# One product instruction per group, its rest on even groups, and three copies moved from VectorE to ScalarE

### Which function is being tuned?

```python
def _cin_layer(X0, Xi, W, b):
    H = W.shape[0]
    F0_, Fi = (X0.shape[1], Xi.shape[1])
    Wr = W.reshape(H, F0_, Fi)
    return jnp.einsum('hjk,bjd,bkd->bhd', Wr, X0, Xi) + b[None, :, None]
X0 = embedded_features        # 1024 x 39 x 16
Xi = X0
res = []
for W, b in Ws:               # 128 x (39*39), 128 x (39*128), 128 x (39*128)
    Xi = _cin_layer(X0, Xi, W, b)
    res.append(Xi.sum(axis=2))
...
h = jnp.concatenate([z, dense_ctx], axis=1)
h = jnp.maximum(h @ W_top1 + b_top1, 0.0)
h = jnp.maximum(h @ W_top2 + b_top2, 0.0)
y = h @ W_top3
```

### What was edited?

The six products of a group come from one instruction with two broadcast operands, where two made three each. The rest's product has a tile of its own, `rest_z`, its own semaphore, and is made in even groups, for the pair that follows, between the group's products and its second chunk; before, it was made in odd groups, for a pair four groups ahead. `z_high` now waits for it. `z_top[:, 0]` is made by ScalarE at the end of group 14 in place of VectorE in group 15, and the two copies of x from PSUM to `x_bd` by ScalarE at the end of groups 6 and 11.

```diff
@@ -158,7 +158,8 @@
         x_bd = sb("x_bd", [P, GPT, F])
 
         x_lay = sb("x_lay", [P, 2, LAYS, QC])
-        z = sb("z", [P, 2, KT + 1, PAIR * P])
+        z = sb("z", [P, 2, KT, PAIR * P])
+        rest_z = sb("rest_z", [REST, PAIR * P])
         z_rest = sb("z_rest", [REST_ROWS, PAIR * P], F32R)
         x1_hi = sb("x1_hi", [P, 4 * P], F32R)
         x1_lo = sb("x1_lo", [P, 4 * P], F32R)
...
@@ -320,6 +322,7 @@
 
 
                 wait(sp, s_z, t, GPT, QG * (q - 1))
+                wait(sp, s_rest_z, t, PPT, QG // PAIR * (q - 1))
                 if q == 0:
 
                     wait(sp, s_xf, t, XF, XF)
@@ -458,11 +461,10 @@
 
             def z_high(t, pair):
 
-                wait(act, s_z, t, GPT, PAIR * pair + PAIR)
+                wait(act, s_rest_z, t, PPT, pair + 1)
                 wait(act, s_cin0, t, PPT, pair)
-                rest = z[0:REST, pair % 2, KT, :]
-                nc.scalar.copy(z_rest[HI:HI + REST, :], rest)
-                nc.scalar.copy(z_rest[HI_AGAIN:HI_AGAIN + REST, :], rest).then_inc(s_zhi, 1)
+                nc.scalar.copy(z_rest[HI:HI + REST, :], rest_z[:, :])
+                nc.scalar.copy(z_rest[HI_AGAIN:HI_AGAIN + REST, :], rest_z[:, :]).then_inc(s_zhi, 1)
 
             def g_copy(t, i):
                 wait(act, s_g, t, GPT, i + 1)
@@ -485,6 +487,23 @@
                                                y_act[(AC * i + m) % ACT_BANKS][:, k * H:(k + 1) * H], ACT.Copy,
                                                scale=x_bd[:, i, j:j + 1])
                 ins.then_inc(s_scaled, 1)
+
+            def res0_copy(t):
+
+                wait(act, s_res0, t, PPT, PPT)
+                wait(act, s_h1p, t, 1, 0)
+                nc.scalar.activation(z_top[:, 0, :], res0[:, :], ACT.Identity, bias=b0_16[:, 0:1]).then_inc(s_ztop0, 1)
+
+            def x_bd_copy(t, half):
+
+                wait(act, s_xt, t, 2, 1 + half)
+                g0 = half * GPT // 2
+                wait(act, s_scaled, t, GPT * AC, AC * (g0 - GPT // 2))
+                wait(act, s_steps, t, GPT * STEPS, STEPS * (g0 - GPT // 2))
+                for n in range(2):
+                    wait(act, s_diag[n], t, 16 * GB * QUARTERS // 2, 16 * GB * (half - 1))
+                nc.scalar.copy(x_bd[:, g0:g0 + GPT // 2, :],
+                               misc[:, 0:GPT // 2 * F].rearrange("p (g f) -> p g f", f=F)).then_inc(s_xbd, 1)
 
             def res1_copy(t):
 
@@ -550,6 +569,12 @@
                                 g_copy(t, i - 2)
                             elif not first:
                                 g_copy(t - 1, GPT - 2 + i)
+                    if i == X_BD_PLACES[1] and not first:
+                        x_bd_copy(t, 1)
+                    if i == X_BD_PLACES[0] and not last:
+                        x_bd_copy(t + 1, 0)
+                    if i == GPT - 2:
+                        res0_copy(t)
                     if not first:
                         if i == 3:
                             relu1(t - 1)
@@ -590,15 +615,11 @@
 
         @block.vector
         def _(dve):
-            def x_bd_copy(t, half, bank=misc):
-
-                wait(dve, s_xt, t, 2, 1 + half)
+            def x_bd_first(half):
+
+                dve.wait_ge(s_xt, 1 + half)
                 g0 = half * GPT // 2
-                wait(dve, s_scaled, t, GPT * AC, AC * (g0 - GPT // 2))
-                wait(dve, s_steps, t, GPT * STEPS, STEPS * (g0 - GPT // 2))
-                for n in range(2):
-                    wait(dve, s_diag[n], t, 16 * GB * QUARTERS // 2, 16 * GB * (half - 1))
-                src = bank[:, 0:GPT // 2 * F].rearrange("p (g f) -> p g f", f=F)
+                src = two_banks[half][:, 0:GPT // 2 * F].rearrange("p (g f) -> p g f", f=F)
                 nc.vector.tensor_copy(x_bd[:, g0:g0 + GPT // 2, :], src).then_inc(s_xbd, 1)
 
             def wrap():
@@ -615,19 +636,25 @@
                 cols = slice(i % QG * P, (i % QG + 1) * P)
                 lay = x_lay[:, q % 2, :, cols]
                 to = z[:, i // PAIR % 2, :, i % PAIR * P:(i % PAIR + 1) * P]
-                if i % PAIR == PAIR - 1:
-                    both = slice((i % QG - 1) * P, (i % QG + 1) * P)
-                    nc.vector.tensor_tensor(z[0:REST, i // PAIR % 2, KT, :], x_lay[0:REST, q % 2, NA + NB, both],
-                                            x_lay[0:REST, q % 2, NA + NB + 1, both], ALU.mult)
-                nc.vector.tensor_tensor(to[:, 0:NB, :], lay[:, 0, :].unsqueeze(1).broadcast_to([P, NB, P]),
-                                        lay[:, NA:NA + NB, :], ALU.mult)
-                nc.vector.tensor_tensor(to[:, NB:KT, :], lay[:, 1, :].unsqueeze(1).broadcast_to([P, NB, P]),
-                                        lay[:, NA:NA + NB, :], ALU.mult).then_inc(s_z, 1)
+                nc.vector.tensor_tensor(to[:, 0:KT, :].rearrange("r (m n) c -> r m n c", m=NA),
+                                        lay[:, 0:NA, :].unsqueeze(2).broadcast_to([P, NA, NB, P]),
+                                        lay[:, NA:NA + NB, :].unsqueeze(1).broadcast_to([P, NA, NB, P]),
+                                        ALU.mult).then_inc(s_z, 1)
+
+            def rest_products(t, pair):
+
+                i = PAIR * pair
+                q = i // QG
+                wait(dve, s_lay[q % 2], t, 16 * LAYOUTS * QUARTERS // 2, 16 * LAYOUTS * (q // 2 + q % 2))
+                wait(dve, s_zlo, t, PPT, pair - 1)
+                both = slice(i % QG * P, (i % QG + PAIR) * P)
+                nc.vector.tensor_tensor(rest_z[:, :], x_lay[0:REST, q % 2, NA + NB, both],
+                                        x_lay[0:REST, q % 2, NA + NB + 1, both], ALU.mult).then_inc(s_rest_z, 1)
 
             def z_low(t, pair):
 
                 wait(dve, s_zhi, t, PPT, pair + 1)
-                nc.vector.tensor_tensor(z_rest[LO:LO + REST, :], z[0:REST, pair % 2, KT, :],
+                nc.vector.tensor_tensor(z_rest[LO:LO + REST, :], rest_z[:, :],
                                         z_rest[HI:HI + REST, :].bitcast(F32), ALU.subtract).then_inc(s_zlo, 1)
 
             def res0_sum(t, pair):
@@ -681,6 +708,8 @@
                         multiply_add(*before, 0)
                     if not (last and i + ZLEAD >= GPT):
                         products(t, i + ZLEAD)
+                    if i % PAIR == 0 and not (last and i + PAIR >= GPT):
+                        rest_products(t, i // PAIR + 1)
                     if before:
                         multiply_add(*before, 1)
                         multiply_add(*before, 2)
@@ -688,22 +717,12 @@
                         x1_low(t, (i + 1) // PAIR)
                     if i % PAIR == 0 and not (last and i + PAIR >= GPT):
                         z_low(t, i // PAIR + 1)
-                    if i == GPT - 1:
-
-                        wait(dve, s_res0, t, PPT, PPT)
-                        wait(dve, s_h1p, t, 1, 0)
-                        nc.vector.tensor_scalar(z_top[:, 0, :], res0[:, :], b0_16[:, 0:1], None,
-                                                ALU.add).then_inc(s_ztop0, 1)
                     if i % PAIR == PAIR - 1 and not (last and i + 1 >= GPT):
                         res0_sum(t, (i + 1) // PAIR)
                     if before:
                         multiply_add(*before, 3)
                         multiply_add(*before, 4)
                         x2_sum(*before)
-                    if i == X_BD_PLACES[1] and not first:
-                        x_bd_copy(t, 1)
-                    if i == X_BD_PLACES[0] and not last:
-                        x_bd_copy(t + 1, 0)
 
             nc.vector.memset(z_rest[:, :].bitcast(F32), 0.0).then_inc(s_zero, 1)
             nc.vector.memset(wt1_dense[:, :], 0.0).then_inc(s_pad, 1)
@@ -740,12 +759,14 @@
 
                 dve.wait_ge(s_first_act, 2 if i == 0 else 4)
                 dve.wait_ge(s_first_dve, 2 if i == 0 else 3)
+                if i == 0:
+                    rest_products(0, 0)
                 products(0, i)
                 products(0, i + 1)
                 if i == 0:
                     z_low(0, 0)
                     for half in range(2):
-                        x_bd_copy(0, half, two_banks[half])
+                        x_bd_first(half)
                 else:
                     x1_low(0, 0)
                     res0_sum(0, 0)
```

More of the change, by code:

```diff
@@ L232, in dlrm_cin_kernel @@
         s_zero = sem("z_rest_cleared")
+        s_rest_z = sem("rest_z_made")
         s_zhi = sem("z_rest_high_made")
```

### What did one profiled run look like?

How to read it: one execution, slowest core, us unless ns; L and a number is a source line. 1 busy time by engine, 2 the same in 40 slices (tenths; PEclk the granted TensorE clock), 3 DMA queues, 4 the chain that set the end, 5 groups by cost and what they waited for, 6 DMA issues and landing times.

```text
span 1381.1 us, 23106 instructions
## 1 busy us (share of the span) xinstructions
PE 1293.5 (94%) x6196; PEld 1051.0 (76%) x6196; DVE 1187.3 (86%) x3131; ACT 891.5 (65%) x2962; POOL 1041.2 (75%) x850
## 2 busy tenths in 40 slices
PE   0689999999999999999999999999999999999998
PEld 0567777887778777887778877787778877788776
DVE  2269999699987999789996899969997899978994
ACT  1157766577766776567775777657775677757773
POOL 7778899678876788677886788857886778845662
PEclk9889999999999999999999999999999999999999
DMA  7121221022111121112210221112211122101000
GB/s 229 30 65 47 39 72 48 21 38 61 46 46 43 29 60 38 39 43 56 58 38 22 46 61 46 45 38 34 55 38 44 43 53 57 37 18 39 6 1 1
DMA packets 100718, 63.18 MB, mean 46 GB/s; under 512 B 71852, under 2 KB 78264, under 8 KB 99933
## 3 DMA queue, kind: packets, MB, share of 16 engines
q1 hardware_dynamic: 89900, 58.95, 16.2%
q0 software_dynamic: 10688, 2.76, 2.6%
HBM read 13.92 MB, written 2.24 MB: 12 GB/s over the span
## 4 chain that ended last, share of the span: by engine, by line
DVE 39%; PE 36%; POOL 13%; issue 10%; ACT 1%; DMA 0%; DVEq 0%; POOLq 0%; ACTq 0%
DVE parts L666 22%; PE y_act L807 11%; PE y_dve L807 10%; POOL parts L412 8%; DVE z L624 5%; DVE z L622 5%; PE misc L841 5%; PE cin L798 4%; POOL emb_first L399 3%; POOL emb L399 2%; DVE x L674 2%; PE g_ps L831 2%; DVE z_rest L630 2%; PE misc L852 1%; DVE z L620 1%
## 5 line engine op out<-in xcount | busy, mean ns | idle before, releaser
L484 ACT ACTIVATE scaled<-y_act,x_bd 128x128 f32<-128x128 f32 x2560 | 723.6, 374 | 398.9 <-PE y_act L807 376.2
L666 DVE SCALAR_TENSOR_TENSOR parts<-y_dve,x_bd,parts 128x128 f32<-128x128 f32 x2432 | 664.1, 338 | 110.5 <-PE y_dve L807 99.8
L412 POOL TENSOR_TENSOR parts<-parts,scaled 128x512 f32<-128x512 f32 x384 | 548.1, 1427 | 128.3 <-ACT scaled L484 105.8
L807 PE MATMUL y_act<-w_hi,x_hi 128*128 128x512 f32 x640 | 328.2, 513 | 12.2 <-DVE x_lo L649 10.5
L399 POOL DMA_INDIRECT emb<-in_tbl,ids_tile x295 | 290.3, 984 | 51.1 <-POOL parts L412 24.1
L807 PE MATMUL y_dve<-w_hi,x_hi 128*128 128x512 f32 (+1 forms) x640 | 269.8, 422 | 23.5 <-DVE parts L666 22.9
L412 POOL TENSOR_TENSOR parts<-scaled 128x512 f32<-128x512 f32 x128 | 164.8, 1287 | 121.5 <-DVE x L674 76.1
L807 PE MATMUL y_act<-w_lo,x_hi 128*128 128x512 f32 x640 | 252.6, 395 | 0.0
L807 PE MATMUL y_act<-w_hi,x_lo 128*128 128x512 f32 x640 | 252.4, 394 | 0.0
L807 PE MATMUL y_dve<-w_hi,x_lo 128*128 128x512 f32 (+1 forms) x640 | 244.2, 382 | 0.0
L807 PE MATMUL y_dve<-w_lo,x_hi 128*128 128x512 f32 (+1 forms) x640 | 243.4, 380 | 0.0
(11 more groups left out here) (102 smaller groups left out, 924.5 us busy)
## 6 DMA issues: line engine op xcount, KB each, us to landing
x_lay<-x_f SPq DMA_DIRECT2D x465, 78.0 KB
emb<-in_tbl,ids_tile POOLq DMA_INDIRECT x295
x_diag<-x_bd SPq DMA_DIRECT2D x256, 9.8 KB
x_lay<-x_f SPq DMA_DIRECT2D x155, 22.0 KB
g_sb<-in_w_t SPq DMA_DIRECT2D x1, 2496.0 KB, 16.3
w<-in_w_t SPq DMA_DIRECT2D x1, 2496.0 KB, 22.0
x_lay<-x_f SPq DMA_DIRECT2D x62, 36.0 KB
turned<-emb SPq DMA_DIRECT2D x7, 312.0 KB, 5.2
```

The source lines that it names most:

```text
L412: nc.gpsimd.tensor_tensor(out_, a, b, ALU.add).then_inc(s_pool, 1)
L484: ins = nc.scalar.activation(to[:, k * H:(k + 1) * H], y_act[(AC * i + m) % ACT_BANKS][:, k * H:(k + 1) * H], ACT.Copy, scale=x_bd[:, i, j ...
L666: nc.vector.scalar_tensor_tensor(out=acc, in0=bank[:, k * H:(k + 1) * H], scalar=x_bd[:, i, j:j + 1], in1=acc, op0=ALU.mult, op1=ALU.add). ...
L807: ins = nc.tensor.matmul(bank[:, 0:hi - lo], x[:, i % 4 * P:(i % 4 + 1) * P], w[:, lo:hi], start=(p == 0), stop=(p == 2))
```

### What were the times without the change?

| what | value |
|---|---|
| time, median of 3 runs | 1381.64 us (1381.25 to 1383.27) |
| the profiled execution: time, span | 1383.57 us, 1381.1 us |
| busy: TensorE, VectorE, ScalarE, GpSimd | 1293.5 (94%), 1187.3 (86%), 891.5 (65%), 1041.2 us (75%) |
| chain that ended last | VectorE 39%, TensorE 36%, GpSimd 13%, issue 10% |
| ScalarE idle before its scalings, for TensorE | 376.2 us |
| VectorE idle before its steps, for TensorE | 99.8 us |
| granted TensorE clock, mean | 0.994 of full speed |
| start of a tile's wait-ended VectorE steps, and of the next tile's | 577.00 and 738.63 us: 161.6 us per tile |
| VectorE, start of three groups | 707.63, 717.49 and 726.60 us |

### What did the forecast say?

TensorE bounds layer 2 and the tower, VectorE the other eleven or twelve groups per tile. Of 7 us saved per tile about 4 reach the end: 8 x 4 = 32 us, hence 1350 us, range 1334 to 1376.

### Did it help?

Change in run time: +0.9%.

The changed kernel takes 1393.85 us (median of 4 runs, 1393.04 to 1397.94), beside 1382.29 us for the kernel before: ratio 1.009, interval [1.0068, 1.0111]. It is 11.6 us slower. The profiled execution took 1397.94 us and spans 1396.0 us, so it is the slowest of the four, 4 us over the median.

A forecast was written before the change was run, and what follows sets the result against it.

The forecast's parts named there:

- the 7 us per tile to be saved: VectorE's forecast saving: near 5 us from merged products in twelve groups, 2.2 us from z_top 0 and two x_bd copies.
- ScalarE would stall there for 1.5 to 2.5 us, then work on: At z_high in even groups: ScalarE waits for the same group's rest product, then does two scalings.
- sum unchanged: Moving the rest's product shifts 0.68 us of VectorE from odd to even groups, with the same total.
- one instruction meets at most one such wait: Merged product on VectorE: one turn-taking wait for GpSimd at most, so 1.5 us in place of 1.9 per group.
- The prediction's example product: Second of a group's two products, from 719.26, said to end when GpSimd's addition of 719.07 to 720.49 has ended.
- The way to the other side: Strongest case against a gain: GpSimd's addition between merged and rest products, ScalarE stalled over 3 us, 1400 us; slower 0.10.

The follow-up runs named there:

- the late order: Changed kernel, rest's product still in even groups, with z_high behind ScalarE's fifth scaling and z_low behind VectorE's x2 sum: 1356.13 us.

### Why was the prediction wrong?

The prediction said 1350 us, 32 us faster; measured were 1393.85 us, 11.6 us slower. It had read rightly where the limits lie: the four groups with the end of layer 2 and the tower take 45.9 us per tile in both kernels with TensorE busy all of it, and in the other twelve VectorE is busy 111.1 of 115.8 us. (That is 9.65 us per group on average and not 9.1: the starts that it went by give 9.86 and 9.11 us.) It had also seen that ScalarE would now wait for a product made in the same group. It put the wrong price on this wait, and on the merge. The gap between forecast and result is 44 us: the rest's new place is 21.6 us of it. Without it the kernel took 1373.23 us, a gain of 10 where 32 us were forecast; the merge, which stood for 5 of the 7 us per tile to be saved, gave 1.5 us in all when put alone into the kernel before.

**Main cause: the rest's product in its new place.** Put alone into the kernel before, this move made it 27.1 us slower (1410.33 us against 1383.22); taken alone out of the changed kernel, it gave 21.6 us (1373.23 us, 10.0 us under before). So that the place is the cause is shown. How it costs is shown in part; two things are seen. The high part of the rest, on ScalarE, stands between a group's third and fourth scaling, and now waits for a product that VectorE makes in the same group, behind the group's products: 168.9 us in 56 waits, 3.0 us each. With the product made early enough, still in even groups, ScalarE waited 2.4 us in all and the time fell to 1381.37 us, 13.5 us better. With the two casts of the high part and the low part's subtraction moved behind the work that others wait for, the rest's place in even groups cost 9.6 us and no longer 21.6 (27.5 us under before with it, 37.1 without). Both put some 12 to 13.5 us on the wait, if the costs add; in the first a third of the gain in a tile was VectorE's busy time (0.6 of 1.7 us in twelve groups), so the waits alone may be less. The other 8 to 10 us come with 26 us more VectorE busy time when the product lies in even groups; that VectorE's time is how they come is argued, not shown.

**The step that failed most** was "ScalarE would stall there for 1.5 to 2.5 us, then work on", with the wait left to ScalarE's idle time. The stall was 3.0 us on average. ScalarE did have idle time, and it took most of the stall: its waits for TensorE fell from 376.2 to 231.9 us, by 144 us against 168.9 us of new waiting. But the stall lies ahead of two scalings, GpSimd's last two additions, and the next group's first VectorE steps. GpSimd waited for ScalarE 202.6 us in place of 139.9 (and for VectorE 39.6 in place of 76.1), TensorE's weight loads waited 34.7 us for ScalarE in place of 13.4, and VectorE's idle time grew by 1.4 us in twelve groups of a tile. An engine's total idle time doesn't tell what a stall at one point costs. The rest's product was also booked as "sum unchanged"; it went from 705 to 1333 ns over the whole run, with GpSimd's addition between it and the merged products in the timeline.

**The merge was over-priced, by what comes after it.** The prediction took 0.4 us off VectorE per group and 5 us per tile. Alone, the merge took 0.54 us off the products per group (1856 to 1318 ns), more than forecast, and the kernel gained 1.5 us in all, 0.2 us per tile. Of 68.8 us saved in the products (59 us when the records' overlap is left out) 47.4 us came back in a later instruction with two operands in SBUF, the low part of the rest, 627 to 1368 ns: a wait for GpSimd avoided at one instruction was met at another. In the twelve groups per tile for which the saving was forecast, nothing was left: VectorE was busy 110.9 us in place of 111.1, and they took 116.3 us in place of 115.8. An even group shows the balance: 1.17 us less in the products, 1.35 us more in the low part; an odd group, whose products met no addition, gained 0.07 us. So the step that one instruction meets at most one such wait fits the records, and the step that this lowers VectorE's sum failed. (The prediction's example product ended 0.4 us behind GpSimd's addition, at 720.90 against 720.49, and not with it.) In the changed kernel the products, the rest and the low part together take more of VectorE per pair of groups than before, by the means of their records: 2 x 1562 + 1333 + 750 = 5207 ns in place of 2 x 1856 + 705 + 627 = 5044 ns.

**The copies were nearly right.** 2.2 us per tile were to leave VectorE, about 4 of 7 us saved to reach the end. Moved alone, they gave 1375.97 us, 7.6 us less than before, of 15.4 us by their records, and VectorE's busy time fell by 10.1 us. In the twelve groups of a tile that is 1.5 us less busy time and 1.2 us gained. (The products and the rest's product took 3.1 us more in that run, which is part of the difference between 15.4 and 10.1.)

**The way to the other side was named, with too small a chance.** It said that GpSimd's addition slips in between the merged product and the rest's, that ScalarE stalls for over 3 us, that each even group costs 0.3 us more, and that the time is 1400 us. In 54 of 64 cases the rest's product took over 1.2 us; the stall was 3.0 us on average, 4.8 us at most; the cost was 0.18 us per even group (11.6 / 64), at 1393.85 us. So the picture held and its size was a little high; the chance given to "slower" was 0.10. The slip is not needed for the loss: with the move alone the rest's product took 528 ns on average, and the loss was larger. The traces of before had enough to see the danger. An estimate from their durations, from VectorE's first steps of an even group on: 1.1 (steps) + 1.5 (products) + 0.7 (rest) + 0.8 (high part) + 1.1 (scaling) + 1.4 (GpSimd's third addition) + 1.0 (its preparation of a gather) + 1.3 us (its fourth addition) = 8.9 us of an even group of some 10 us, with no room for more than one wait of 1.1 us for GpSimd. In the changed kernel's timeline this chain fills the group, from 564.95 to 574.97, and VectorE waits at its end. The prediction listed these pieces and never summed them.

The sum of the three parts alone is +27.1 - 1.5 - 7.6 = +18.0 us; together they gave +11.6. They are not independent, since each shifts where VectorE and GpSimd meet.

### What carries over to other kernels?

When an edit makes an engine wait for something produced in the same step, sum that chain up to the next engine's buffer before pricing anything else; idle time of the waiting engine as a total is no room for a stall in front of work that others wait for. Where instructions of two engines take turns, count an avoided wait only after asking which later instruction meets the other engine instead. And place small side work (here two casts of 0.4 us and a subtraction) behind the work that feeds others: that order alone was worth 27.1 us with the rest's product in odd groups, nearly as much as the 32 us that the whole change was meant to bring; how much of it is the cast's and how much the subtraction's place was not tried.

### What did the runs show of the hardware?

An 18 x 256 subtraction on VectorE took 0.42 us undisturbed and 1.77 us when GpSimd's addition began beside it; its mean over a run lay between 433 ns (with the late order) and 1368 ns (with the merge alone), with the same size and operands. The rest's product likewise went from 528 to 1334 ns between runs. The size of such an instruction says little about its price.

The six products as one instruction of 768 columns with both operands broadcast took 0.95 us undisturbed, the two of 384 columns 0.54 us each. By these records the merge by itself saves 0.13 us of instruction time, and 0.07 us from the start to the next instruction's start (0.94 to 0.87 us, since two neighbouring records overlap). All that it saved beyond that was waiting.

An addition of one scalar per partition over 128 columns, from SBUF to SBUF, took 1.27 to 1.29 us on VectorE in six of the eight tiles of the kernel before, each time beside an addition of GpSimd that had started 0.10 us earlier. In the first tile, beside GpSimd's preparation of a gather only, it took 0.27 us. On ScalarE it took 0.45 to 0.47 us in every tile.

```profile
225.06 0.96 POOL L399 DMA_INDIRECT emb<-in_tbl,ids_tile  x1 [0.16 <-POOL parts L412]
225.12 0.27 DVE L695 TENSOR_SCALAR z_top<-res,b 128x128 f32<-128x128 f32 x1
...
712.59 2.70 POOL L412 TENSOR_TENSOR parts<-parts,scaled 128x512 f32<-128x512 f32 x2
712.69 1.27 DVE L695 TENSOR_SCALAR z_top<-res,b 128x128 f32<-128x128 f32 x1
```

The Trainium skill, SBUF — State Buffer, Who interferes with whom, says that `tensor_scalar` on VectorE can enter a mode that takes the path shared with GpSimd; this trace agrees, with 1.0 us between the two cases. So an instruction with one tensor input can wait for GpSimd too.
